# A ViT layer with three blocks on one core: the second half of its second attention with float32 matmul operands instead of 16-bit high and low parts

**Profile.** One profiled execution on the slowest core, in us unless ns is written; L12 is line 12 of the kernel. 1 busy time (PEld: TensorE's weight loads), 2 busy tenths in 40 slices (PEclk: granted clock), 3 DMA queues, 4 the chain that ended last, 5 costly groups with the idle time before them and its releaser, 6 DMA issues.

```text
span 358.7 us, 9631 instructions
## 1 busy us (share of the span) xinstructions
PE 265.0 (74%) x3837; PEld 223.4 (62%) x3837; DVE 293.0 (82%) x655; ACT 196.9 (55%) x402; POOL 141.2 (39%) x184
## 2 busy tenths in 40 slices
PE   0753878787977859786878768986978578587586
PEld 0442566585877649775777667775967477565353
DVE  6679867679889997999799979998999787667533
ACT  3554354864973766466655757475747645543220
POOL 5306313444446064515442544254405440742101
PEclk9988699999998998999898989898999696999698
DMA  7961001001000001000100010000000000000000
GB/s 243 405 116 46 0 3 47 0 2 46 3 2 3 2 3 57 2 3 0 55 0 0 0 55 0 0 0 13 3 2 3 11 2 2 13 0 6 11 0 13
DMA packets 4887, 10.46 MB, mean 29 GB/s; under 512 B 1205, under 2 KB 2325, under 8 KB 4853
## 3 DMA queue, kind: packets, MB, share of 16 engines
q1 hardware_dynamic: 4852, 10.00, 8.8%
HBM read 9.21 MB, written 0.79 MB: 28 GB/s over the span
## 4 chain that ended last, share of the span: by engine, by line
DVE 49%; PE 20%; issue 13%; ACT 7%; POOL 5%; DMA 4%; SPq 2%; DVEq 0%; ACTq 0%; POOLq 0%
DVE mkd_hi L812 6%; DMA w_f<-in_w_ff 4%; DVE mvd_lo L745 3%; DVE xn L693 3%; DVE xr L875 3%; PE a_psum L1024 2%; PE a_psum L993 2%; PE a_psum L986 2%; DVE kd_lo L732 2%; DVE s_lo L677 2%; PE a_psum L988 2%; PE a_psum L987 2%; DVE e L831 2%; DVE mrow_max L826 2%; DVE k_lo L679 2%
## 5 line engine op out<-in xcount | busy, mean ns | idle before, releaser
L327 POOL TENSOR_TENSOR ve<-mv,eps_c 128x1 f32<-128x1 f32 x32 | 6.2, 193 | 108.2 <-DVE mv L688 108.2
L370 POOL TENSOR_TENSOR mkd_lo<-mqk_lo,head_mask 96x768 f16<-96x768 f16 x16 | 27.1, 1712 | 39.6 <-DVE mqk_lo L679 39.6
L812 DVE TENSOR_TENSOR mkd_hi<-mqk_hi,head_mask 96x768 f16<-96x768 f16 x16 | 30.8, 1964 | 0.0
L1024 PE MATMUL a_psum<-h1s_hi,wqkv_hi 128*128 128x128 f16 x96 | 22.9, 239 | 6.6 <-DVE q_lo L679 3.6
L342 POOL TENSOR_TENSOR p<-e,row_inv 128x768 f32<-128x768 f32 x8 | 12.8, 1595 | 28.8 <-DVE row_inv L767 28.8
L993 PE MATMUL b_psum<-wp_hi 128*128 128x384 f16 x85 | 23.9, 380 | 0.0
L1024 PE MATMUL a_psum<-h1s_rest,wqkv_lo 128*128 128x128 f16 x96 | 23.1, 240 | 0.0
L1024 PE MATMUL a_psum<-h1s_rest,wqkv_hi 128*128 128x128 f16 x96 | 23.0, 240 | 0.0
L1024 PE MATMUL a_psum<-h1s_lo,wqkv_hi 128*128 128x128 f16 x96 | 22.9, 239 | 0.0
L1024 PE MATMUL a_psum<-h1s_hi,wqkv_lo 128*128 128x128 f16 x96 | 22.8, 238 | 0.0
L986 PE MATMUL a_psum<-wp_hi,x_hi 128*128 128x192 f16 x48 | 15.3, 320 | 8.9 <-DVE wp_lo L663 8.4
(11 more groups left out here) (249 smaller groups left out, 1327.7 us busy)
## 6 DMA issues: line engine op xcount, KB each, us to landing
x_f<-in_x SPq DMA_DIRECT2D x8, 384.0 KB, 3.0
wqkv_f<-in_w_qkv SPq DMA_DIRECT2D x3, 768.0 KB, 8.5
w_f<-in_w_ff SPq DMA_DIRECT2D x1, 768.0 KB, 10.9
out_h<-res SPq DMA_DIRECT2D x8, 96.0 KB, 1.6
wp_f<-in_w_patch SPq DMA_DIRECT2D x1, 576.0 KB, 4.6
wo_f<-in_w_out SPq DMA_DIRECT2D x1, 576.0 KB, 9.9
w_f<-in_w_ff SPq DMA_DIRECT2D x1, 576.0 KB, 13.5
rows_b<-in_row_vectors SPq DMA_DIRECT2D x1, 486.0 KB, 7.1
```

The source lines that it names most:

```text
L370: last = nc.gpsimd.tensor_tensor(keep(mkd_lo[:, half]), repeated(mqk_lo, half), head_mask[:, :, :, :], ALU.mult)
L812: last = nc.vector.tensor_tensor(keep(mkd_hi[:, half]), repeated(mqk_hi, half), head_mask[:, :, :, :], ALU.mult)
L1024: last = nc.tensor.matmul(ps, left, right, start=(n == 0), stop=(n == len(steps) - 1))
```

**Starting point.**

| | before |
|---|---|
| time, median of 3 runs | 360.07 us (359.94 to 360.4) |
| span of the profiled execution (its time has no record apart from it) | 358.7 us |
| granted TensorE clock, mean | 0.915 |
| PE busy | 265.0 us, 74%, 3837 instructions |
| DVE busy | 293.0 us, 82%, 655 instructions |
| ACT busy | 196.9 us, 55%, 402 instructions |
| POOL busy | 141.2 us, 39%, 184 instructions |
| chain that ended last | DVE 49%, PE 20%, issue 13%, ACT 7%, POOL 5% |

**Reference program.**

```python
attn = jax.nn.softmax(attn, axis=-1)                              # [B, 12, 64, 64]
attn = jnp.einsum('bhnm,hg->bgnm', attn, W_w) + b_w[None, :, None, None]   # second mixing
reaction = 3.0 * jnp.einsum('bhnk,bhkm->bhnm', attn - eye, attn) + attn
attn = attn + lamb[None, :, None, None] * reaction
out = jnp.einsum('bhnm,bhmd->bhnd', attn, v)                      # d = 16
out = out.transpose(0, 2, 1, 3).reshape(B, N, C)
return out @ W_proj + b_proj
```

**Change tried.** Behind the second softmax, r (the flipped probabilities), at (the flipped mixed attention), mvd, zd, c and the weights mix2 and mp are kept as float32, and each product is one float32 matmul instead of three 16-bit ones. The pairs of high and low parts become one copy out of PSUM each, r and at with one half on ScalarE and the other on VectorE; c is copied by ScalarE alone. VectorE fills zd in four additions, which take the place of one addition, a low part and eight copies; mvd is filled by ScalarE alone. The preparation of mp's and mix2's parts goes, so the projection's result is no longer scaled. On every engine the loop over three cycles is written out.

```diff
+            def fp32_product(dst, a, b, first=True, last=True):
+                return nc.tensor.matmul(dst, a, b, start=first, stop=last)
...
-                    last = product(remixed[:, c, :], r_hi[:, b, k, :], r_lo[:, b, k, :], mix2_hi[:, :], mix2_lo[:, :])
+                    last = fp32_product(remixed[:, c, :], r_f[:, b, k, :], mix2_f[:, :, :].rearrange("p h m -> p (h m)"))
...
-                        last = product(b2_psum[toks, 0, a * 2 * D2:(a + 1) * 2 * D2], at_hi[:, a, toks], at_lo[:, a, toks],
-                                       mvd_hi[:, i, a, :], mvd_lo[:, i, a, :])
+                        last = fp32_product(b2_psum[toks, 0, a * 2 * D2:(a + 1) * 2 * D2], at_f[:, a, toks], mvd[:, i, a, :])
...
-                        last = product(ps, zd_hi[:, i, a, :], zd_lo[:, i, a, :], at_hi[:, a, toks], at_lo[:, a, toks])
+                        last = fp32_product(ps, zd[:, i, a, :], at_f[:, a, toks])
...
-                    last = product(bank(b2_psum, 0, DIM), c_hi[:, half, :], c_lo[:, half, :], mp_hi[:, half, :], mp_lo[:, half, :],
-                                   half == 0, half == 1)
+                    last = fp32_product(bank(b2_psum, 0, DIM), c_f[:, half, :], mp_f[:, half, :], half == 0, half == 1)
...
 # VectorE
+            def copied(src_done, src, free, ready, dst, done, prev):
+                dve.wait_ge(src_done, done)
+                freed(dve, free, prev)
+                nc.vector.tensor_copy(dst, src).then_inc(ready, 1)
...
-            def mv_blocks(t, done, prev):
-                dve.wait_ge(S["mv_lo_ready"], done)
-                by_image((mvd_lo,), (mv_lo,), D2, S["u_done"], S["mvd_ready"], done, prev)
...
-            def r_split(t, done, prev, j):
-                lo_part(S["r_hi_ready"][j], S["r_lo_ready"][j], flat(r_lo[0:HALF, j, :, :]), bank(b2_psum, j, BANK)[0:HALF],
-                        flat(r_hi[0:HALF, j, :, :]), done)
-            def at_split(t, done, prev, j):
...
+            def r_copy(t, done, prev):
+                copied(S["r_done"][1], bank(b2_psum, 1, BANK)[0:HALF], S["remixed_done"], S["r_ready"][1], flat(r_f[0:HALF, 1, :, :]), done, prev)
+            def at_copy(t, done, prev):
+                copied(S["at_done"][1], three(bank(b2_psum, 1, HB * P)), S["c_done"], S["at_ready"][1], at_f[:, HB:PAIRS, :], done, prev)
+            def z_blocks(t, done, prev):
...
-                nc.vector.tensor_tensor(flat(z[:, :, :]), zu[:, :], v_part[:, :], ALU.add).then_inc(S["z_ready"], 1)
-            def z_blocks(t, done, prev):
-                lo_part(S["z_hi_ready"], S["z_lo_ready"], z_lo[:, :, :], z[:, :, :], z_hi[:, :, :], done)
-                dve.wait_ge(S["z_lo_ready"], done)
-                by_image((zd_hi, zd_lo), (z_hi, z_lo), D2, S["c_done"], S["zd_ready"], done, prev)
-            def c_split(t, done, prev):
...
+                for i in range(TILE_IMAGES):
+                    for hd in range(2):
+                        toks, cols = slice(i * TOKENS, (i + 1) * TOKENS), slice(hd * D2, (hd + 1) * D2)
+                        last = nc.vector.tensor_tensor(zd[hd * TOKENS:(hd + 1) * TOKENS, i, :, cols], zu[toks, :, cols], v_share[toks, :, cols], ALU.add)
...
 # ScalarE
+            def r_copy(t, done, prev):
+                hi_part(S["r_done"][0], bank(b2_psum, 0, BANK)[0:HALF], S["remixed_done"], S["r_ready"][0],
+                        flat(r_f[0:HALF, 0, :, :]), done, prev)
+            def at_copy(t, done, prev):
+                hi_part(S["at_done"][0], three(bank(b2_psum, 0, HB * P)), S["c_done"], S["at_ready"][0], at_f[:, 0:HB, :], done, prev)
+            def c_copy(t, done, prev):
+                hi_part(S["c_done"], bank(b2_psum, 1, 2 * P)[0:HALF], S["proj_done"], S["c_ready"], flat(c_f[:, :, :]), done, prev)
...
 # every engine
-            with dve.Fori(1, TILES - 4) as t:
+            for t in range(1, TILES - 4):
                 cycle(*(step_args(t + n) for n in (4, 3, 2, 1, 0)))
```

More of the change, by code:

```diff
@@ L159, in vit_layer @@
         mqk_hi, mqk_lo = hi_lo("mqk", [HALF, 4, P])
-        v_f = sb("v_f", [P, DIM])
-        mv_hi, mv_lo = hi_lo("mvv", [P, PAIRS, 2 * D2])
+        v_f = sb("v_f", [P, PAIRS, 2 * D2])
         v_part = sb("v_part", [P, DIM])
         mkd_hi, mkd_lo = hi_lo("mkd", [HALF, 2, TILE_IMAGES * CHUNKS, SLOTS, MC])
-        mvd_hi, mvd_lo = hi_lo("mvd", [P, TILE_IMAGES, PAIRS, 2 * D2])
+        mvd = sb("mvd", [P, TILE_IMAGES, PAIRS, 2 * D2])
         s_hi, s_lo = hi_lo("s", [HALF + 1, 2, CHUNKS, P])
@@ L168, in vit_layer @@
         p2 = sb("p2", [P, CHUNKS2, HEADS, MC2])
-        r_hi, r_lo = hi_lo("r", [HALF + 1, 2, CHUNKS2 // 2, P])
+        r_f = sb("r_f", [HALF + 1, 2, CHUNKS2 // 2, P])
         a_f = sb("a_f", [P, HEADS, CHUNKS2, MC2])
[L171 to L176, removed]
+        at_f = sb("at_f", [P, PAIRS, P])
+        zu = sb("zu", [P, PAIRS, 2 * D2])
+        zd = sb("zd", [P, TILE_IMAGES, PAIRS, 2 * D2])
+        c_f = sb("c_f", [HALF, 2, P])
         h3, h3_b = sb("h3", [P, DIM]), sb("h3_b", [P, DIM])
@@ L181, in vit_layer @@
         res = sb("res", [P, DIM])
-        ORDER = ("wp", "wq", "wk", "wv", "wo", "w1", "w2", "mw", "mp", "fw")
+        ORDER = ("wp", "wq", "wk", "wv", "wo", "w1", "w2", "mw", "fw")
         BACK_LOADS = 3 + H6 + 1 + HEADS + 1
@@ L203, in vit_layer @@
                  "h_stats_ready h_moments_ready ve3_ready rs3_ready h_b_ready xn3_ready tr3_done y_hi_ready y_lo_ready "
[L204 to L207, removed]
+                 "mqk_done mv_done mqk_hi_ready mqk_lo_ready v_f_ready mkd_hi_ready "
+                 "v_part_ready mkd_lo_ready mvd_ready mixed_done mrow_max_ready mshifted_ready mexp_ready mrow_sum_ready "
+                 "mrow_inv_ready p2_ready remixed_done a_ready u_done zu_ready zd_ready "
+                 "c_done c_ready proj_done h3_ready h3_b_ready h3_stats_ready h3_moments_ready ve4_ready "
                  "rs4_ready xn4_ready xr_ready xc_ready tr4_done xq_ready ffn_done res_ready res_stored")
@@ L211, in vit_layer @@
         for n in ("q_done q_hi_ready q_lo_ready pt_done pt_hi_ready pt_lo_ready o_done o_hi_ready o_lo_ready ff1_done gelu_ready "
-                  "s_done s_hi_ready s_lo_ready r_done r_hi_ready r_lo_ready at_done at_hi_ready at_lo_ready").split():
+                  "s_done s_hi_ready s_lo_ready r_done r_ready at_done at_ready").split():
             S[n] = [sem(f"{n}{j}") for j in range(2)]
@@ L297, in _ @@
                 load_x(t, t)
-            with sp.Fori(0, TILES - 4) as t:
+            for t in range(0, TILES - 4):
                 load_x(t + 4, t + 4)
@@ L387, in v_share @@
                 pool.wait_ge(S["v_f_ready"], done)
-                freed(pool, S["z_ready"], prev)
-                nc.gpsimd.tensor_tensor(v_part[:, :], v_f[:, :], lam_v[:, :], ALU.mult).then_inc(S["v_part_ready"], 1)
+                freed(pool, S["zd_ready"], prev)
+                nc.gpsimd.tensor_tensor(v_part[:, :], flat(v_f[:, :, :]), lam_v[:, :], ALU.mult).then_inc(S["v_part_ready"], 1)
             def norm4(t, done, prev):
@@ L423, in _ @@
             norm1(*first)
-            for blocks in (mkd_hi, mkd_lo, mvd_hi, mvd_lo, zd_hi, zd_lo):
+            for blocks in (mkd_hi, mkd_lo):
                 nc.gpsimd.memset(blocks.ap().bitcast(F32), 0.0).then_inc(blocks_zeroed, 1)
+            for blocks in (mvd, zd):
+                nc.gpsimd.memset(blocks[:, :, :, :], 0.0).then_inc(blocks_zeroed, 1)
             pool.wait_ge(consts_ready, 4)
@@ L435, in _ @@
                                          same_key2[:, :].unsqueeze(1).to_broadcast([HALF + 1, HEADS, MC2]), ALU.mult))
[L436 to L440, removed]
+            mix1_flat = mix1_f[:, :, :, :, :].rearrange("p a k h m -> p a (k h m)")
+            then(nc.gpsimd.tensor_copy(mix1_hi[:, :, :], mix1_flat))
+            nc.gpsimd.tensor_tensor(mix1_lo[:, :, :], mix1_flat, mix1_hi[:, :, :], ALU.subtract).then_inc(mix_ready, 1)
             lam = lam_b.unsqueeze(2).to_broadcast([P, HEADS, D2])
@@ L450, in _ @@
             cycle(step_args(4), step_args(3), step_args(2), step_args(1), first)
-            with pool.Fori(1, TILES - 4) as t:
+            for t in range(1, TILES - 4):
                 cycle(*(step_args(t + n) for n in (4, 3, 2, 1, 0)))
@@ L515, in mv_blocks @@
             def mv_blocks(t, done, prev):
-                by_image(S["mv_hi_ready"], mv_hi, mvd_hi, D2, S["u_done"], S["mvd_hi_ready"], done, prev)
+                by_image(S["v_f_ready"], v_f, mvd, D2, S["u_done"], S["mvd_ready"], done, prev)
             def exp1(t, done, prev):
@@ L551, in mv_split @@
             def mv_split(t, done, prev):
-                hi_part(S["mv_done"], bank(b1_psum, 0, DIM), S["v_part_ready"], S["v_f_ready"], v_f[:, :], done, prev, WEIGHT_DOWN)
-                hi_part(S["v_f_ready"], v_f[:, :], S["mvd_ready"], S["mv_hi_ready"], flat(mv_hi[:, :, :]), done, prev)
+                hi_part(S["mv_done"], bank(b1_psum, 0, DIM), S["v_part_ready"], S["v_f_ready"], flat(v_f[:, :, :]), done, prev, WEIGHT_DOWN)
```

(91 more changed lines are left out.)

12 lines of the change are left out of this document (removed).

**Predicted.** VectorE, busy for 82% of the span, was taken to bound the full cycles. 360 us less 24.5 us (15 full cycles, 8 tail, 1.5 start) plus 4 us for TensorE gave about 339 us, range 330 to 350 us 8 times in 10.

**After the run.** Faster: a run takes 4.4% less time than it did.

| | before | after |
|---|---|---|
| time, median of 4 runs each | 360.24 us (359.94 to 363.72) | 345.61 us (344.86 to 350.05) |
| ratio, 95% interval | | 0.9564 (0.9513 to 0.9615) |
| span of the profiled execution | 358.7 us | 343.0 us (its time 344.86 us) |
| PE / DVE busy | 265.0 / 293.0 us | 267.8 / 263.8 us |
| ACT / POOL busy | 196.9 / 141.2 us | 185.1 / 134.8 us |

The kernel is faster by 14.6 us between the medians, and by 4.4% by the ratio; the forecast was 339 us, 330 to 350. In the comparisons further on the kernel before was more scattered (355.35 to 365.24 us), and the ratios there are of its undisturbed runs, so they are not quotients of the medians.

The account below looks back on a forecast made before the run.

Parts of the forecast that it names:

- VectorE bounds the full cycles, 3 us in each of five: In the five cycles with a1 and b2, less VectorE work was to save 3 us each, 15 us together.
- TensorE's charge: On each tile's path, 34 float32 matmuls for 102 short 16-bit ones were to cost perhaps 0.5 us, 4 us in all.
- the 1.1 us forecast at z: At z, a low part and eight copies go against four additions at 0.25 us each: 1.1 us net saved per tile.
- GpSimd's long subtraction stalls the next operation instead: On VectorE, the GpSimd subtraction that stalled mvd_lo's copy (1.56 us) would probably stall the operation after it.
- The keys' high part limits the gain from z and mvd to 1.8 us: In the full cycle, k_hi's end leaves at most 1.8 us open before k_lo, unless the keys come earlier too.
- A written-out loop is worth nothing: On every engine, writing out the loop over three cycles was counted as nothing.
- 8 us in the three tail cycles: In the three tail cycles, the serial chain of b2 itself was to get shorter, saving 8 us.
- Float32 matmuls at 0.21 us each, 0.5 us on the path of a tile: On TensorE, float32 matmuls at no more than 0.21 us each were to cost perhaps 0.5 us a tile, 4 us in all.
- The start: At the kernel's start, dropping the projection's weight parts was to save 1.5 us.
- The other side: On TensorE, float32 matmuls taking 0.31 us without overlap lose 50 us against 32 us gained: 375 us; slower given 0.07.

**Why the prediction was right, and where it was not.**

The change took 14.6 us from 360.24 us (ratio 0.9564, 0.9513 to 0.9615) against 21 us forecast. The main cause is VectorE's time in the full cycles: the two stretches of its order with at, z and mvd took 7.41 us of each full cycle before and take 5.36 us after, and 6.92 us with most of the removed VectorE work put back as operations that nobody reads. With that work back the kernel took 351.86 us instead of 345.61 us, and in the profiles the five cycles that have a1 and b2 together took 7.6 us longer, of the 16.0 us that they had lost. With the loop over three cycles put back as well it took 353.3 us, against 345.03 us without the work: 8.3 us, a little over half of the gain. This is no exact share: what was put back is 2.45 of the 3.80 us of busy time that VectorE had lost in a cycle, and in the second pair of profiles only 4.8 of 9.9 us lie in the five cycles.

**VectorE bounds the full cycles, 3 us in each of five: right.** They lost 3.0, 3.8, 3.6, 3.3 and 2.3 us in the profiles, 16.0 us, where 15 us was forecast ahead of TensorE's charge. VectorE's busy time over the whole span fell by 29.2 us, where 32 us was forecast (the 1.1 us forecast at z holds only with z's own addition, 0.36 us, which goes too and was not named). One cycle, 37.3 us before and 33.7 us after, divides like this; the last column is the changed kernel with VectorE's work put back and its loop written out:

| stretch of VectorE's order | before | after | work back |
|---|---|---|---|
| patch sum to low part of queries and keys (mqk_lo) | 5.78 | 5.54 | 5.74 |
| mqk_lo to first q_lo (with the key-block products) | 5.24 | 4.65 | 4.67 |
| q_lo to zu (with at) | 2.74 | 2.27 | 2.73 |
| zu to k_lo (z, mvd) | 4.67 | 3.09 | 4.19 |
| k_lo to the row maximum (with c) | 9.87 | 9.53 | 9.55 |
| row maximum to the next patch sum | 8.98 | 8.61 | 8.66 |

The two stretches with at, z and mvd give 2.05 us of the 3.6 us, and they give 1.56 us back when the work returns. The low part of c, 0.4 us, comes back at no cost: VectorE waits for the projection in its stretch anyway. Of the 0.34 us by which that stretch is shorter, 0.31 us lie at the scaling and clipping (xr and xc, 2.11 us before and 1.80 us after), which run beside GpSimd operations. The 0.6 us of the key-block products is not VectorE's removed work (it stays away when that is put back) and not GpSimd's removed subtraction for mvd's low part either (344.96 us and 3.65 us for the pair with it back). The first of the two products had lasted 3.42 us, across both of GpSimd's products, and lasts 1.74 us now; what changed this is open. The last stretch is no sign of the change: it varies from 7.6 to 8.7 us among the full cycles of the changed kernel, and with TensorE's clock. With loop and work put back it took 7.6 and 7.3 us in two cycles at the granted clock 1.00 (2.4 GHz), and 9.0 us in one at 0.93. The clock was 0.91 to 0.92 in the four full cycles before and 0.94 to 0.96 after, so it may have a share in the gain, at most the 0.5 us of 3.4 us a cycle by which this stretch is shorter on average.

**GpSimd's long subtraction stalls the next operation instead: right.** It makes x_lo, the low part of the input, and held the last copy into mvd for 1.56 us before, and holds the last addition into zd for 1.61 us after, where the other three take 0.25 us, as estimated. The Trainium skill, in "SBUF — State Buffer", section "SBUF: two separate sides", says that a VectorE instruction with two SBUF inputs, as this addition, and a GpSimd instruction share a port pair that one holds to its end; the trace agrees, 1.66 us of x_lo beside the 1.61 us.

**The keys' high part limits the gain from z and mvd to 1.8 us: held, but not put to the test.** The stretch from zu to k_lo got shorter by 1.6 us, but k_hi is not what limits it: k_lo still starts 0.7 us behind the end of k_hi, which now ends 14.9 us into the cycle instead of 16.8 us. What holds k_lo back is VectorE itself, at the long addition into zd and the normalisation behind it.

**A written-out loop is worth nothing: right.** With the loop put back into the changed kernel it took 345.03 us; written out alone in the old kernel the ratio was 1.0031 (0.9975 to 1.0087).

**8 us in the three tail cycles: wrong, and this is the step that failed.** The tail, in which the early stages have run dry, got no shorter: 74.7 us after, against 73.6 us before (76.5 us in a second profile, with only the loop written out). The forecast took the whole serial chain of r, at, z and c as the path there. But in the last cycle VectorE's part of it is hardly on the path: with 2.3 us of the VectorE work back the cycle took 20.7 us instead of 20.6 us. There TensorE runs six filler matmuls between a transpose and the product that reads it, and the copies end while these run: with an idle copy put ahead of r's, the second of the two ended at 331.95 and the mixing began at 332.33. In the cycle before, the work cost 0.5 us at the same granted clock (25.1 us with work and loop back, 24.7 us without, both at 0.93), and in the first tail cycle, which has no fillers, 0.6 us, or 3.2 us with the loop back too. By these runs the work removed from VectorE was worth 1 to 4 us of the tail, and TensorE took them back. What TensorE does itself is on the path, and that grew: it was busy for 58.6 us of the tail instead of 53.9 us, and with one 16-bit pass for each float32 matmul, the low parts left out, the tail was 7.4 us shorter, 6.3 us of them in the last two cycles.

**Float32 matmuls at 0.21 us each, 0.5 us on the path of a tile: the price right, the sum too small.** A mixing matmul takes 0.22 us at the full clock (1.77 us for 8). But a 16-bit one is 0.043 us there, so three make 0.13 us and the 8 mixings alone lose 0.7 us a tile (1.77 against 24 x 0.043 = 1.03 us). At the projection two float32 matmuls end 0.2 us later than six 16-bit ones did, in the cycle before the last. The Trainium skill, in "FP8 and Floating Point Precision", section "TensorE Precision Notes", gives true float32 four passes through the array; here it is 0.22 against 0.043 us, a factor of five and not four. What makes the difference no run here separates.

**The start: 1.5 us forecast, 0.8 us measured.** The projection's low part had taken 1.82 us, long for its 384 columns (the 1152 of mw_lo took 1.29 us); after the change the conversion of the int8 weights behind it took 1.62 instead of 0.74 us.

Put together: 7.7 us in the tail that did not come (6.5 us forecast there net of TensorE's charge, 1.15 us lost in this pair of profiles), 0.7 us less at the start, and 3.5 us more in the full cycles than the net forecast of 12.5 us: with these the 20.5 us of the forecast's sum become the 15.7 us by which the spans differ. So the time fell into the forecast's range partly by luck: the full cycles gave more than was counted where the tail gave nothing. The other side, float32 matmuls that lose 50 us against 32 us gained, was far off: TensorE's busy time rose by 2.8 us.

**What to carry to other kernels.**

Price a change stage by stage: in a pipeline that fills, runs and drains, the same operations are the path in the full cycles (1.8 us for 2.5 us of VectorE here) and nearly free at the end of the drain (0.1 us for 2.3 us in the last cycle), where filler matmuls and TensorE's order hide them. Trading three short 16-bit matmuls for one float32 one moves work from the splitting engines to TensorE: in this kernel it paid in the cycles that VectorE sets, and cost in those that TensorE sets. If removed work is suspected as the cause, put it back with results that nobody reads, and compare how much busy time came back with how much had gone: only what was put back is tested. Look also at which stages the difference lies in, because cycles of one and the same kernel differed by up to 2 us with TensorE's granted clock.

**What the runs showed of the hardware that was not expected.**

- A VectorE copy of 96x512 out of PSUM into float32 takes 678 ns, the same as the subtraction into 16 bits that it replaced (678 ns), and 128x384 takes 544 ns in both: the saving was in the count alone.
- A float32 matmul of 97x128 by 97x96 takes 0.22 us where a 16-bit one takes 0.043 us, and its trace has two matmul records and two weight loads (128 for the 64 mixings of the run).
- When a VectorE operation that had met a GpSimd operation goes, the next one takes over the stall: about 1.4 us went from mvd's last copy (1.56 us, the others 0.18) to zd's last addition (1.61 us, the others 0.25), and the like from the scaling (xr, 1152 to 293 ns on average) to the clipping (xc, 460 to 1122 ns).
- Two products on VectorE and two on GpSimd, started within 0.3 us of each other, ran in two ways: 3.42 and 0.90 us on VectorE beside 1.65 us each on GpSimd, or 1.74 and 1.99 us beside 1.63 and 1.95 us. The pair on VectorE takes 4.24 or 3.66 us by it.
